# Scan states summed by one strided instruction, and another order of ScalarE's tiles and decays

**Profiler page.** One profiled execution on the slowest core, in us unless ns is written; L12 is line 12 of the kernel. 1 busy time (PEld: TensorE's weight loads), 2 busy tenths in 40 slices (PEclk: granted clock), 3 DMA queues, 4 the chain that ended last, 5 costly groups with the idle time before them and its releaser, 6 DMA issues.

```text
span 1319.8 us, 27736 instructions
## 1 busy us (share of the span) xinstructions
PE 1216.2 (92%) x12351; PEld 915.1 (69%) x12351; DVE 788.1 (60%) x613; ACT 581.5 (44%) x828; POOL 409.4 (31%) x235
## 2 busy tenths in 40 slices
PE   6999999999899999999999999888989999697876
PEld 6877788777777666676767777667878788484411
DVE  1533869699952667665654334557989999433311
ACT  0231544766552444444444333156768778012100
POOL 5321214777723555666665324100000000000000
PEclk9999998999999999999999999999999999798998
DMA  9487534555534333333442331197767654375897
GB/s 351 180 317 312 212 136 133 164 177 183 180 129 151 128 128 128 128 128 128 152 150 82 142 130 67 46 391 284 259 244 268 214 197 160 116 283 193 337 409 300
DMA packets 61655, 257.92 MB, mean 195 GB/s; under 512 B 7312, under 2 KB 8976, under 8 KB 43616
## 3 DMA queue, kind: packets, MB, share of 16 engines
q1 hardware_dynamic: 54480, 242.18, 50.1%
q10 hardware_dynamic: 6048, 11.01, 2.4%
q0 software_dynamic: 1008, 2.95, 0.6%
HBM read 204.47 MB, written 51.64 MB: 194 GB/s over the span
## 4 chain that ended last, share of the span: by engine, by line
PE 65%; DVE 15%; issue 7%; DMA 5%; SPq 3%; ACT 3%; POOL 3%; DVEq 0%; POOLq 0%; ACTq 0%
PE pk L876 19%; PE pk L626 8%; PE pk L900 7%; PE pk L929 5%; PE pk L886 5%; PE pk L917 5%; DVE big L1747 4%; PE pk L603 4%; POOL fill_l L526 2%; PE pk L912 2%; DVE big L1724 2%; PE pk L595 2%; SPq L450 2%; DMA big<-k_spill 1%; DVE sc L1548 1%
## 5 line engine op out<-in xcount | busy, mean ns | idle before, releaser
L1724 DVE TENSOR_REDUCE big<-pk 128x4 f32<-128x2048 f32 (+1 forms) x100 | 224.9, 2249 | 192.2 <-PE pk L900 192.0
L1747 DVE TENSOR_TENSOR big<-big 128x2048 f32<-128x2048 f32 x97 | 222.3, 2292 | 32.2 <-ACT big L1353 13.2
L1172 ACT ACTIVATE big<-pk 128x512 f32<-128x512 f32 (+4 forms) x137 | 81.7, 608 | 309.4 <-PE pk L626 129.3
L526 POOL TENSOR_TENSOR fill_l<-big,fill_h 128x512 fp32r<-128x512 f32 x76 | 142.2, 1882 | 147.8 <-ACT fill_h L1172 147.8
L1334 ACT ACTIVATE big<-pk,cols 128x512 f32<-128x512 f32 (+1 forms) x100 | 68.0, 680 | 206.2 <-PE pk L876 127.7
L509 POOL TENSOR_TENSOR rstd<-var,mhalf 128x1 f32<-128x1 f32 x9 | 5.0, 551 | 433.2 <-DVE var L1765 307.2
L556 POOL TENSOR_TENSOR key_l<-big,key_h 128x512 fp32r<-128x512 f32 (+1 forms) x100 | 124.3, 1271 | 40.8 <-ACT key_h L1172 40.8
L626 PE MATMUL pk<-wv_h,fill_h 128*128 128x512 f32 x304 | 122.1, 402 | 10.3 <-POOL fill_l L526 10.3
L1353 ACT ACTIVATE big<-pk 128x1536 f32<-128x1536 f32 (+2 forms) x98 | 123.8, 1263 | 0.0
L626 PE MATMUL pk<-wv_h,fill_l 128*128 128x512 f32 x304 | 120.6, 397 | 0.0
L626 PE MATMUL pk<-wv_l,fill_h 128*128 128x512 f32 x304 | 120.4, 396 | 0.0
(11 more groups left out here) (325 smaller groups left out, 2178.2 us busy)
## 6 DMA issues: line engine op xcount, KB each, us to landing
big<-in_moe SPq DMA_DIRECT2D x96, 512.0 KB, 14.0
big<-in_ctxT SPq DMA_DIRECT2D x24, 1024.0 KB, 6.9
k_spill<-big SPq DMA_DIRECT2D x24, 1024.0 KB, 4.8
big<-k_spill SPq DMA_DIRECT2D x24, 1024.0 KB, 4.9
big<-v_spill SPq DMA_DIRECT2D x24, 1024.0 KB, 5.3
v_spill<-big SPq DMA_DIRECT2D x56, 256.0 KB, 3.8
big<-in_ctxT SPq DMA_DIRECT2D x54, 256.0 KB, 3.5
big<-in_w SPq DMA_DIRECT2D x6, 1024.0 KB, 10.6
```

Source lines behind the costliest of these rows:

```text
L526: nc.gpsimd.tensor_tensor(fill_l[i % 3][:, :, :], fill_raw[i % 3], fill_h[i % 3][:, :, :].bitcast(F32), ALU.subtract).then_inc(fill_split, 1)
L1172: return nc.scalar.activation(dst, src, ACT.Copy)
L1724: V.tensor_reduce(peak[:, b, 4 * g:4 * g + 4], pk[:, 0:4, 0:KEYS[b]], AX, ALU.max).then_inc(max_done, 1)
L1747: V.tensor_tensor(p_sum, p_sum, p_T[T % 2], ALU.add).then_inc(added, 1)
```

**Old kernel.**

| | before |
|---|---|
| median of 3 runs | 1325.61 us (1322.26 to 1326.28) |
| profiled execution, its own time | 1321.75 us |
| its span | 1319.8 us |
| PE busy | 1216.2 us (92%) |
| DVE busy | 788.1 us (60%) |
| ACT busy | 581.5 us (44%) |
| POOL busy | 409.4 us (31%) |
| granted TensorE clock, 235 to 370 us | 1.00 |

**Computes.**

```python
delta = jax.nn.softplus(dt @ dt_proj_w.T + dt_proj_b)
A = -jnp.exp(A_log)

def step(hst, inp):
    u_tk, d_tk, B_tk, C_tk = inp
    dA = jnp.exp(d_tk[:, :, None] * A)
    dBu = (d_tk * u_tk)[:, :, None] * B_tk[:, None, :]
    hst = hst * dA + dBu
    y = jnp.einsum('bds,bs->bd', hst, C_tk)
    return (hst, y)
...
_, ys = jax.lax.scan(step, h0, xs)
```

**Change tried.** VectorE sums the 16 states of a chunk by one reduction that reads them with a stride of 128 elements, in place of three halvings and a last addition. ScalarE takes one tile between the two halves of a decay and four behind the second half (before: three, two of them in the first chunk, and two); tile 30 now comes after the first half of the first chunk instead of ahead of it.

```diff
@@ -1284,7 +1284,7 @@
             act.wait_ge(*act_s["eA2"])
             act.wait_ge(*dve_s["gam2"])
             ternary_round(2, "w3")
-            fill_takes(30)
+            fill_takes(29)
 
             def decay(c, half):
                 dA = R(t["dA"] + (c % 2) * 2048, NS, P)
@@ -1298,7 +1298,7 @@
                 if c >= 2:
                     act.wait_ge(*dve_s[f"sc{c - 2}"])
                 decay(c, 0)
-                fill_takes(30 + 5 * c + 2)
+                fill_takes(30 + 5 * c)
                 decay(c, 1).then_inc(*act_s.done(f"dA{c}"))
                 fill_takes(30 + 5 * c + 4)
             fill_takes(FILLED - 3)
@@ -1651,9 +1651,7 @@
                 link(V.memset(dA[:, :, 0:1], 0.0))
                 step(V.tensor_tensor_scan(hsf, dAf, hsf, 0.0, ALU.mult, ALU.add), f"sc{c}")
                 link(V.tensor_tensor(hs, banks(4, 16), hs, ALU.mult))
-                for n in (8, 4, 2):
-                    link(V.tensor_tensor(hs[:, 0:n, :], hs[:, 0:n, :], hs[:, n:2 * n, :], ALU.add))
-                step(V.tensor_tensor(dl[:, c, :], hs[:, 0, :], hs[:, 1, :], ALU.add), f"ys{c}")
+                step(V.tensor_reduce(dl[:, c, :], hs.rearrange("p s t -> p t s"), AX, ALU.add), f"ys{c}")
             for c in range(DC):
                 m = V.scalar_tensor_tensor(out=ud[:, c, :], in0=uc[:, c, :], scalar=cols[:, 60 + c:61 + c],
                                            in1=dl[:, c, :], op0=ALU.mult, op1=ALU.add)
```

**After the run.** The kernel needs nearly the same time, 0.36% more.

The changed kernel takes 1330.49 us (median of 20 runs) against 1325.39 us for the kernel before (20 runs): ratio 1.0036, 95% interval 1.0018 to 1.0053. By the ratio that is 4.8 us slower (2.4 to 7.0); the forecast of 2.7 us lies inside this interval. The profiled execution has a span of 1330.3 us and took 1332.06 us.

A forecast was written before the change was run, and what follows sets the result against it. The prediction took TensorE, held up by a ring of ScalarE's copies, VectorE's scan and GpSimd's blocked subtraction, as the bound: +5.0 us for longer stalls less 2.3 us for the end wait gave +2.7, 1328 us, range 1318 to 1333.

The forecast's parts named there:

- the sum: Whole kernel: +5.0 us for eight longer TensorE stands, -2.3 us for the wait that goes, together +2.7 us, 1328 us.
- The subtraction stands still while the scan runs: Value-tile stage: GpSimd's subtraction, issued inside VectorE's scan, takes 4.67 us; TensorE stands 8 times for it, 9.5 us in all.
- Each stand grows by 0.63 us: Value-tile stage: ScalarE's later copies delay scan and blocked subtraction, so each of TensorE's eight stands grows by 0.63 us: +5.0.
- The strongest way to the other side: Value-tile stage: subtraction gets in ahead of the scan; 9.5 us of stalls and the end wait go: 1314 us.
- The wait at the end goes: End of stage: first scan starts a tile and a half earlier, so TensorE's 2.31 us wait for the scans' result goes: -2.3.
- The strided sum is off the path: VectorE's sum, replacing 4.57 us of halvings and last addition: no change for the ring; seven of eight savings fall into idle time.

**Why the prediction was right, and what it left out.**

The prediction forecast 1328 us: +5.0 us for longer stands of TensorE, its waits for GpSimd's subtraction, less 2.3 us for a wait at the end that goes. 1330.49 us were measured. Direction, range and mechanism were right. The measured +4.8 us has an interval of 2.4 to 7.0, which holds the forecast of +2.7, so the times alone don't show that the sum was too small; the traces show costs that it left out. Its highest chance, 0.40, was for the same, against 0.34 for slower; the measured loss, 0.36%, is small, but the interval of its ratio (1.0018 to 1.0053) doesn't hold 1.

**The main cause.** The change is slower because ScalarE takes only one tile between the two halves of a decay, its exponentials for one chunk of channels. That makes its next copy, and with it the scan and the GpSimd subtraction that the scan blocks, later against TensorE: TensorE's eight stands, one for each scan, grow from 9.5 to 15.0 us. The scans, one in each round of five tiles, stand 16.02 us apart instead of 15.10. With the new order of takes alone and the old halvings the kernel had a ratio of 1.0031 (1.0012 to 1.0050), as the whole change with 1.0036 (1.0018 to 1.0053). With two tiles between the halves, and all else of the change, the stands were back at 9.5 us, the scans back at 15.10 us apart, and the ratio was 0.9993 (0.9966 to 1.0019).

**The subtraction stands still while the scan runs: right.** The prediction had it blocked by the scan. It takes 4.67 us when it is issued inside a scan. With each scan replaced by two sums of about the same length that read one operand each, it took 1.38 us in the mean, TensorE's matmuls had no wait for it, rounds fell from 16.02 to 13.78 us (five tiles of 2.72 us are 13.6), and the kernel took 1308.86 us. The Trainium skill, "SBUF — State Buffer", section "Who interferes with whom", says that a Vector instruction with two SBUF inputs contends with a GpSimd instruction that reads SBUF, and that a tensor_reduce on trn2 never does. This case agrees on both: 4.67 us beside the scan, and, with the scans replaced, 1.30 us for a subtraction that ran from 244.84 us inside a strided sum of 244.08 to 247.99 us.

**Each stand grows by 0.63 us: right, for an undisturbed round.** A first stand of 1.14 us before is one of 1.77 us after, and five rounds of the changed kernel in a row take 15.70 us in the mean, the same five before 15.11: 0.59 us each. With no tile between the halves the same reckoning gave stands of 3.4 us, and 3.46 us were measured.

**The strongest way to the other side, the subtraction slipping in ahead of the scan, did not come.** It was issued inside the scan in all eight rounds. The prediction gave this way 11.8 us. The kernel with each scan replaced by two sums, where TensorE's matmuls never wait for the subtraction, took 17.8 us less in its one run than the kernel before, measured beside it (1308.86 against 1326.65 us).

**The wait at the end goes: right.** TensorE's wait of 2.31 us for the scans' result, ahead of its projection, is gone; in the profiled execution the result was ready 8.3 us before TensorE needed it.

**The strided sum is off the path: right.** It takes 3.87 us in the mean where the halvings and the last addition took 4.9, and VectorE waits for ScalarE ahead of every scan. Alone it gave a ratio of 0.9988 (0.9969 to 1.0007) and a wait at the end of 1.4 instead of 2.3 us. Part of the 4.57 us of halvings that the prediction set against the sum was a wait: the third halving, of 256 elements, took 1.54 us in the mean of all eight chunks, where the one of 512 took 0.69. In the last chunk before, it comes just behind the issue of a subtraction:

```profile
357.62 1.28 POOL L526 TENSOR_TENSOR fill_l<-big,fill_h 128x512 fp32r<-128x512 f32 x1 [1.81 <-ACT fill_h L1172]
357.65 1.53 DVE L1655 TENSOR_TENSOR big<-big 128x256 f32<-128x256 f32 x1
```

By an estimate from 0.29 us for 128 elements and 0.69 for 512, about 0.4 us would be its own work, so some 1.1 us of the halvings was GpSimd's. That is as much as the strided sum saves.

**What the sum left out.** The prediction priced a longer stand at its length alone. In the traces it also costs what comes with it. A tile load that lands 0.5 to 0.7 us late came ahead of a stand of 2.4 to 2.5 us instead of about 1.8, and behind such a stand the granted clock fell (0.72 over 5 us, part of it at the lower level of 1.2 GHz): matmuls start 0.43 us apart instead of 0.23. In the changed kernel's trace that made one round 0.7 and the next 1.5 us longer than the rest; with the order of takes alone 0.6 and 1.4. With two tiles between the halves a load 0.75 us late had no such effect.

The profiled execution lost some 3 us more at the end. There another load was 1.96 us late, and the subtraction behind it was issued inside VectorE's clamp of a weight (L1563, 364.30 to 367.39 us), which held it to 3.99 us though the clamp reads one operand:

```profile
364.52 3.99 POOL L526 TENSOR_TENSOR fill_l<-big,fill_h 128x512 fp32r<-128x512 f32 x1 [3.50 <-ACT fill_h L1172]
...
368.57 0.50 PE L626 MATMUL pk<-wv_h,fill_h 128*128 128x512 f32 x1 [1.91 <-POOL fill_l L526]
```

TensorE stood a ninth time, and from the last scan's start to the projection it took 22.6 us, with the order of takes alone 19.3. In this one execution the projection comes at 372.58 us instead of 364.13, 8.45 us later; 0.63 for each of the eight stands (5.0), 2.2 for the two long rounds and 3.3 at the end, less 2.3 for the wait that went, make 8.2.

That execution took 1332.06 us, 1.6 us more than the median. How often a load is late was seen in one execution of each kernel only. So how much of these losses is in the median, and with it whether the forecast's sum was too small there, stays open.

**What to carry to other kernels.**

Where one engine serves a ring of others in program order, moving its work sooner for one consumer makes it late for another: count, for each item between two long blocks, how late it starts, and let the engine catch up before the next block. Before you shorten an instruction, look whether its engine waits in every round; here a saving of 1 us a scan had idle time to fall into. Look for pairs of instructions that hold each other back, here a scan with two SBUF operands and a GpSimd subtraction: with the scans replaced by sums the stage ran at 13.78 us a round, within 0.2 us of TensorE's own 13.6.

**What the runs showed of the hardware.**

The strided sum over 2048 elements with a stride of 512 bytes took 3.87 us in the mean in the changed kernel and 3.90 with the scans replaced; sums over 2048 elements that lie in a row took 2.29 us on the same engine. The Trainium skill, "SBUF — State Buffer", section "Door 1: The DMA port swizzle", has it that accesses that cross to another 16-byte line pay a penalty; with every access on a new line, this case agrees, at 1.7 times the time. The strided sum also writes 128 results of 16 elements each, and the sums in a row 16 results of 128. That is unlikely to be what costs: another reduction of the changed kernel (L1729), with 16 results and a stride of 64 bytes, takes 0.85 us for 400 elements, while 512 in a row take 0.68 (L1669) and 1152 in a row, with 16 results, 1.36 (L1517):

```profile
L1517 DVE TENSOR_REDUCE sc<-big 128x16 f32<-128x1152 f32 x1 | 1.4, 1355 | 0.0
...
L1729 DVE TENSOR_REDUCE sc<-big 128x16 f32<-128x400 f32 x1 | 0.8, 848 | 0.0
```

By an estimate from these rows, 0.56 us for 400 in a row, the stride costs some 0.7 ns an element in the small one and 0.77 in the large one.

GpSimd's subtraction took 4.67 us when issued inside a scan, 3.29 inside a product with two SBUF operands and 3.99 inside the clamp, and ended 1.1 to 1.2 us behind each of them; inside sums, and with nothing against it, it took 1.28 to 1.30. The other way round, a halving of 256 elements issued 0.03 us behind a subtraction took 1.53 us.

The cost of a stand grew out of proportion to its length. In the undisturbed rounds stands of 1.1 to 1.9 us left the granted clock at 1.00; stands of 2.38, 2.54 and 3.46 us were followed by a stretch at a lower one, and with the last kind in every round a round took 18.7 to 20.3 us, where 17.3 were worked out. The length of the stand alone does not decide it: at the end of the changed kernel's stage one of 1.91 us was followed by a granted clock of 0.66 from 370 to 375 us.
